# Self-attention scores in 32-row array tiles, and weighted sums in shared PSUM banks

## What was changed

The queries are no longer masked: a score product takes only the 32 rows of its head group from the rotated queries and the masked keys, and two groups are issued alternately into two banks (`score_pair`). Self-attention scores use banks 0, 1, 2 and 5, in pairs. The weighted sums of self attention claim a shared bank (`pv_0` to `pv_3` in `MISC`) in place of bank 5. The fourth context-key projection goes to bank 3 and stands ahead of the first scores, and its ScalarE copies ahead of the first exponential.

```diff
 MISC = (["ln1_0", "k_0", "q_0", "k_1", "q_1", "ln1_1", "v_0", "cv_0", "cv_1", "k_2", "q_2", "v_1",
-         "k_3", "q_3", "cv_2", "cv_3", "wo_0", "ln2_0", "kx_4"]
-        + [f"xq_0_{i}" for i in range(HP)] + ["kx_5", "kx_6", "wo_1", "kx_7", "cv_4", "ln2_1"]
+         "k_3", "q_3", "pv_0", "cv_2", "pv_1", "cv_3", "wo_0", "pv_2", "ln2_0", "kx_4"]
+        + [f"xq_0_{i}" for i in range(HP)] + ["kx_5", "pv_3", "kx_6", "wo_1", "kx_7", "cv_4", "ln2_1"]
...
-        sbank = lambda u: bank[u % 3]
+        sbank = lambda u: bank[(0, 1, 2, 5)[u % 4]] if u < NU1 else bank[u % 3]
-        kxbank = lambda i: bank[min(3 + i, 5)]
+        kxbank = lambda i: bank[3 + i % 3]
...
-            mask_q(1)          # GpSimd; mask_q(2), mask_q(3) and VectorE's mask_q0() go too
...
+            copy_kx(3)         # ScalarE, ahead of its loop; was at j == 3
...
             def divide_ot(quad):
-                dve.wait_ge(pv_full, quad + 1)
-                link(nc.vector.reciprocal(rsum[:], pvb[:, QT:2 * QT]))
+                ps, free = misc_read(dve, f"pv_{quad}")
+                link(nc.vector.reciprocal(rsum[:], ps[:, QT:2 * QT]))
...
+            def score_pair(u):
+
+                quad, g = u // 4, u % 4
+                if u >= 4:
+                    pe.wait_ge(s_sub, u - 2)
+                if u == 2:
+                    pe.wait_ge(kx_free, 3)
+                if g == 0:
+                    pe.wait_ge(q_rotated, quad + 1)
+                    pe.wait_ge(k_masked, quad + 1)
+                for pp in range(2):
+                    for b2 in range(2):
+                        b, t = 4 * quad + 2 * pp + b2, (2 * pp + b2) * S
+                        for i in range(2):
+                            grp = slice(32 * (g + i), 32 * (g + i + 1))
+                            ins = mm(sbank(u + i)[b2 * S:(b2 + 1) * S, pp * HG * S:(pp + 1) * HG * S],
+                                     qr[grp, quad % 2, t:t + S], kM[grp, b].rearrange("p i t -> p (i t)"),
+                                     start=True, stop=True)
+                            if pp and b2:
+                                ins.then_inc(s_full, 1)
...
             def attend(quad):
-                if quad == 0:
-                    pe.wait_ge(kx_free, HP)
-                else:
-                    pe.wait_ge(pv_copied, quad)
+                ps, full = claim(f"pv_{quad}")
...
             queries_keys(1)
-            scores(0)
-            scores(1)
-            scores(2)
             context_keys(3)
+            score_pair(0)
+            score_pair(2)
             transpose_xn(1, 1)
-            scores(3)
...
-                if i + 4 < NU and not 12 <= i <= 19:
-                    scores(i + 4)
+                if i < 12 and i % 2:
+                    score_pair(i + 3)
```

More of the change, by code:

```diff
@@ L191, in decoder_layer @@
         k_rotated, q_rotated = sem("k_rotated"), sem("q_rotated")
-        q0_masked = sem("q0_masked")
-        q_masked = sem("q_masked")
         k_masked = sem("k_masked")
@@ L311, in inverse_std @@
                                         ALU.pow).then_inc(rstd_ready, 1)
[L313 to L318, removed]
             def mask_k(quad):
@@ L369, in _ @@
             nc.gpsimd.memset(PTx[:], 0.0).then_inc(zeroed, 1)
-            mask_q(1)
-            mask_q(2)
             mask_k(2)
@@ L374, in _ @@
                 split_chunk(c)
-            mask_q(3)
             mask_k(3)
@@ L467, in copy_t @@
                     if u >= NPT:
-                        act.wait_ge(pv_full, (u - NPT) // 4 + 1)
+                        b, n = misc(f"pv_{(u - NPT) // 4}")
+                        act.wait_ge(misc_full[b], n + 1)
                     nc.scalar.copy(PT[:, u % NPT, :], tbank(u)[:, :]).then_inc(t_copied, 1)
@@ L473, in copy_t @@
                     if u >= NU1 + 2:
-                        act.wait_ge(pv_full, 4 + u - 2 - NU1 + 1)
+                        act.wait_ge(pv_full, u - 2 - NU1 + 1)
                     src = tbank(u)[:, :].rearrange("p (c s) -> p c s", s=S)
@@ L490, in bias_ot @@
             def bias_ot(quad):
-                act.wait_ge(pv_copied, quad + 1)
+                b, n = misc(f"pv_{quad}")
+                act.wait_ge(misc_free[b], n + 1)
                 o = OT[:, quad * QT:(quad + 1) * QT]
@@ L496, in copy_xq @@
             def copy_xq(hf):
-                act.wait_ge(s_full, NU1 if hf else NU1 // 2)
                 for hp in range(HP):
@@ L502, in copy_otx @@
             def copy_otx(p):
-                act.wait_ge(pv_full, 4 + p + 1)
+                act.wait_ge(pv_full, p + 1)
                 if p >= 2:
@@ L569, in _ @@
                     copy_t(j - 2)
-                if j == 3:
-                    copy_kx(3)
                 if j == 4:
@@ L668, in rotate @@
                         dve.wait_ge(k_masked, 1)
-                    if not k and quad == 3:
-                        dve.wait_ge(q_masked, 1)
+                    if not k and quad >= 2:
+                        dve.wait_ge(s_full, 4 * (quad - 1))
                     dst = (kr if k else qr)[:, quad % 2, :].rearrange("p (b s) -> p b s", s=S)
                     nc.vector.tensor_tensor(dst, t[:, 0], t[:, 1], ALU.add).then_inc(ready, 1)
[L674 to L680, removed]
             def mask_k1():
@@ L715, in divide_ot @@
                     dve.wait_ge(q_rotated, 4)
-                nc.vector.tensor_tensor(OT[:, quad * QT:(quad + 1) * QT], pvb[:, 0:QT], rsum[:],
-                                        ALU.mult).then_inc(pv_copied, 1)
-                dve.wait_ge(pv_copied, quad + 1)
+                nc.vector.tensor_tensor(OT[:, quad * QT:(quad + 1) * QT], ps[:, 0:QT], rsum[:],
+                                        ALU.mult).then_inc(free, 1)
+                b, n = misc(f"pv_{quad}")
+                dve.wait_ge(misc_free[b], n + 1)
             def add_x2(hf):
@@ L829, in _ @@
             rotate(0)
-            mask_q0()
             normalise(1, x_sb)
@@ L945, in context_keys @@
                     if i == 3:
-                        pe.wait_ge(kx_free, 3)
+                        pe.wait_ge(kx_free, 1)
                     ps, full = kxbank(i), kx_full
@@ L990, in context_values @@
                 mm(ps[:, :], ctxT_sb[:, p * P:(p + 1) * P], xwv_sb[:, :], start=True, stop=True).then_inc(full, 1)
-            def scores(u):
[L993 to L996, removed]
-                    if quad == 0:
-                        pe.wait_ge(q0_masked, g + 1)
-                    else:
[L1000 to L1024, removed]
@@ new lines, in scores @@
+            def scores(u):
+                pe.wait_ge(s_sub, u - 2)
+                p = u - NU1
+                if p % TPH == 0:
+                    for hp in range(HP - 2, HP):
+                        b, n = misc(f"xq_{p // TPH}_{hp}")
+                        pe.wait_ge(misc_free[b], n + 1)
+                if p == TPH:
+                    for i in (2 * HP - 2, 2 * HP - 1):
+                        b, n = misc(f"kx_{i}")
+                        pe.wait_ge(misc_free[b], n + 1)
+                for hp in range(HP):
+                    for b2 in range(2):
+                        b = 2 * p + b2
+                        ins = mm(sbank(u)[b2 * S:(b2 + 1) * S, hp * P:(hp + 1) * P],
+                                 qx[:, hp, b * S:(b + 1) * S], kxM[:, hp, b].rearrange("p j t -> p (j t)"),
+                                 start=True, stop=True)
@@ L1031, in transpose_p @@
                     pe.wait_ge(p_ready, u - NU1 + 1)
-                if u < 2:
-                    pe.wait_ge(kx_free, u + 1)
+                if u == 0:
+                    pe.wait_ge(kx_free, HP)
                 if u >= 2:
@@ L1057, in attend @@
                                 ptg = PT[:, (4 * quad + g) % NPT, :].rearrange("p (c s) -> p c s", s=S)
-                                mm(pvb[32 * g:32 * (g + 1), col:col + S], VM[:, b2, tile, g, a, :],
+                                mm(ps[32 * g:32 * (g + 1), col:col + S], VM[:, b2, tile, g, a, :],
                                    ptg[:, (2 * pp + a) * 2 + b2, :], start=(a == 0), stop=(a == 1),
@@ L1063, in attend @@
                         ptg = PT[:, (4 * quad + g) % NPT, :].rearrange("p (q a t) -> p q a t", q=2, a=2)
-                        ins = mm(pvb[32 * g:32 * (g + 1), QT:2 * QT].rearrange("p (q t) -> p q t", q=2),
+                        ins = mm(ps[32 * g:32 * (g + 1), QT:2 * QT].rearrange("p (q t) -> p q t", q=2),
                                  ones_h[:, a, :], ptg[:, :, a, :], start=(a == 0), stop=(a == 1),
                                  skip_group_check=True)
-                ins.then_inc(pv_full, 1)
+                ins.then_inc(full, 1)
             def project_o(hf):
@@ L1091, in cross_attend @@
                 pe.wait_ge(t_copied, u + 1)
-                pe.wait_ge(pv_copied, 4 + p)
+                if p:
+                    pe.wait_ge(pv_copied, p)
                 b, n = misc(f"cv_{p}")
@@ L1107, in cross_project @@
                 ps, full = claim(f"xwo_{p}")
```

(4 more changed lines are left out.)

## The computation

```python
q = apply_rope(proj(x, Wq, bq), cos, sin) * scale      # B=16, H=16, S=64, head dim 8
k = apply_rope(proj(x, Wk, bk), cos, sin)
v = proj(x, Wv, bv)
attn = softmax(einsum('bhsd,bhtd->bhst', q, k), axis=-1)
out = einsum('bhst,bhtd->bhsd', attn, v)               # then Wo, bias, residual
# afterwards: x + cross_attention(layernorm(x), ctx), then x + experts(layernorm(x))
```

## Where the time went without the edit

| | us |
|---|---|
| time, median of 3 runs | 192.01 (191.16 to 194.23) |
| span of the profiled execution | 190.1 |
| TensorE matmul busy | 165.1 (87%) |
| VectorE busy | 134.7 (71%) |
| ScalarE busy | 115.7 (61%) |
| GpSimd busy | 81.8 (43%) |

### Profiler output for the unedited kernel

One profiled execution on the slowest core, in us unless ns is written; L12 is line 12 of the kernel. 1 busy time (PEld: TensorE's weight loads), 2 busy tenths in 40 slices (PEclk: granted clock), 3 DMA queues, 4 the chain that ended last, 5 costly groups with the idle time before them and its releaser, 6 DMA issues.

```text
span 190.1 us, 4163 instructions
## 1 busy us (share of the span) xinstructions
PE 165.1 (87%) x1599; PEld 103.2 (54%) x1599; DVE 134.7 (71%) x279; ACT 115.7 (61%) x227; POOL 81.8 (43%) x78
## 2 busy tenths in 40 slices
PE   7576985999999689849999799997998799999992
PEld 2134543665657346635757687653664566666661
DVE  3468998969989627986184554888787987556642
ACT  2148178795788385658779974653649344555450
POOL 1459560847445000763052440074443455544540
PEclk9999999999999999996999999999999999999997
DMA  5980000031221200100000000000000001000001
GB/s 143 304 280 0 0 2 3 0 84 56 59 58 57 78 0 3 59 14 2 10 0 3 2 3 0 0 5 0 0 3 2 0 3 38 17 0 3 2 3 55
DMA packets 6900, 6.43 MB, mean 34 GB/s; under 512 B 736, under 2 KB 5312, under 8 KB 6880
## 3 DMA queue, kind: packets, MB, share of 16 engines
q1 hardware_dynamic: 6480, 5.63, 10.0%
q10 hardware_dynamic: 400, 0.53, 0.9%
HBM read 5.63 MB, written 0.52 MB: 32 GB/s over the span
## 4 chain that ended last, share of the span: by engine, by line
PE 53%; DVE 16%; ACT 14%; issue 7%; POOL 5%; DMA 3%; POOLq 1%; DVEq 0%; ACTq 0%
PE bank L930 6%; PE bank L1006 6%; PE bank L932 6%; PE bank L931 6%; DVE xn_sb L638 4%; PE bank L1175 4%; PE bank L1037 4%; PE bank L1100 4%; ACT Vx L487 3%; PE bank L1110 3%; DMA x_sb<-x_dram 3%; PE bank L1179 2%; POOL rstd L310 2%; PE bank L1159 2%; ACT ex L460 2%
## 5 line engine op out<-in xcount | busy, mean ns | idle before, releaser
L339 POOL TENSOR_TENSOR qG<-qG 128x512 f16<-128x512 f32 (+1 forms) x26 | 30.1, 1157 | 38.4 <-ACT qG L527 38.3
L520 ACT ACTIVATE qG<-bank 128x512 f32<-128x512 f32 (+1 forms) x28 | 16.7, 597 | 24.4 <-PE bank L932 24.4
L798 DVE TENSOR_TENSOR qG<-bank,qG 128x512 f32<-128x512 f32 (+1 forms) x28 | 19.3, 690 | 13.0 <-PE bank L932 11.5
L695 DVE TENSOR_REDUCE mx<-bank 128x8 f32<-128x512 f32 x24 | 16.3, 680 | 6.1 <-PE bank L1022 4.5
L527 ACT CAST qG<-qG 128x512 f16<-128x512 f32 (+1 forms) x28 | 17.1, 612 | 5.5 <-DVE qG L802 3.5
L460 ACT ACTIVATE ex<-sh 128x512 f32<-128x512 f32 x24 | 15.2, 632 | 6.6 <-DVE sh L698 6.5
L1006 PE MATMUL bank<-kM,qG 128*64 128x256 f32 x128 | 16.9, 390 | 1.3 <-DVE qG L679 1.3
L1175 PEld LDWEIGHTS bank<-wd_sb,qG 128*128 128x128 f16 (+1 forms) x224 | 14.7, 98 | 6.2 <-ACT qG L527 0.7
L698 DVE TENSOR_TENSOR sh<-bank,mx 128x512 f32<-128x512 f32 x24 | 16.6, 692 | 1.6 <-ACT ex L460 0.8
L1175 PE MATMUL bank<-wd_sb,qG 128*128 128x128 f16 (+1 forms) x224 | 17.1, 219 | 0.6 <-ACT qG L527 0.6
L802 DVE TENSOR_TENSOR qG<-bank,qG 128x512 f32<-128x512 f32 x22 | 15.2, 692 | 0.7
(11 more groups left out here) (131 smaller groups left out, 380.7 us busy)
## 6 DMA issues: line engine op xcount, KB each, us to landing
stage<-w_gate_dram SPq DMA_DIRECT2D x3, 256.0 KB, 6.6
stage<-w_up_dram SPq DMA_DIRECT2D x3, 256.0 KB, 2.6
stage<-w_down_dram SPq DMA_DIRECT2D x3, 256.0 KB, 2.9
x_sb<-x_dram SPq DMA_DIRECT2D x2, 256.0 KB, 5.7
out_dram<-x_sb SPq DMA_DIRECT2D x2, 256.0 KB, 2.3
ctxT_sb<-ctxT_dram ACTq DMA_DIRECT2D x1, 384.0 KB, 4.7
sel_sb<-selector_dram SPq DMA_DIRECT2D x1, 352.0 KB, 6.4
qG<-attn_w_dram SPq DMA_DIRECT2D x1, 320.0 KB, 5.9
```

Of the source, the lines that this page charges most:

```text
L339: nc.gpsimd.tensor_tensor(hs[0:r, u % 2, 1, :], hh[0:r, u % 2, :], hs[0:r, u % 2, 0, :], ALU.subtract).then_inc(h_lo, 1)
L520: nc.scalar.activation(sg[0:r, u % 2, :], gbank(u)[0:r, :], ACT.Silu).then_inc(sg_ready, 1)
L695: link(nc.vector.reduce_max(mx[:, u % 2, :], v, AX.X))
L798: nc.vector.tensor_tensor(dst, ubank(u)[0:r, :], sg[0:r, u % 2, :], ALU.mult).then_inc(hu_ready, 1)
```

## Timing with the edit

Change in run time: +5.3%.

The changed kernel took 202.96 us (median of 4, 201.59 to 204.21) beside 192.72 us for the kernel before: a ratio of 1.053, 95% interval 1.0467 to 1.0593. It is slower by about 10 us, more than three times what was forecast.

What follows compares the result with a forecast made beforehand. From 44 to 56 us TensorE looked like the limit, with VectorE busy for 11.56 of 12.00 us. Start -1.3, middle about +1 net, bank +3.25: some 3 us slower, 195.0 us, range 191.0 to 197.8.

Steps and rivals of the forecast that it cites:

- the middle of self attention: Stretch up to the second normalisation: VectorE starving for scores eats the gains; about +1 us net.
- two gaps of 1 to 1.5 us: VectorE starves twice, as scores 12 and 13 follow the second weighted sum, 14 and 15 the output projection.
- the gains: Paired scores save some 6 us of TensorE between 32 and 56 us; VectorE's gaps allow at most about 3 us.
- the gain of 1.3 us at the start: Four query masks leave VectorE ahead of the first scores (2.46 us), part going to the fourth key projection: about 1.3 us gained.
- From the first cross scores to the end: A dense chain follows the first cross scores, so nothing absorbs the slip ahead of them; no size given.
- One smaller term: First weighted sum, in a shared bank, must wait for the fourth group's key rotation; costs little, no size given.
- The bank: Fifth context-key projection waits behind the third division in one shared bank; it and the first cross scores slip about 3.25 us.
- Two units' scores in 32-row tiles: If four array tiles run together, a pair takes about as long as one unit's scores, 1.01 us.

Runs made afterwards that it cites:

- both losses removed: Changed kernel with each score pair one loop step earlier and the third and fourth weighted sums in bank 5: 192.21 us, ratio 1.0003.

## Review

### Why the prediction had the direction right and the size wrong

**Main cause.** The changed kernel issues its score pairs at a place in TensorE's order where they queue behind a weighted sum and a projection that wait for VectorE and ScalarE, and VectorE, nearly full before (busy for 11.56 of 12.00 us in the middle), starves. Issuing each pair one loop step earlier, and nothing else, brought the kernel from 202.96 to 194.19 us (ratio to the kernel before 1.053 and 1.0079). That is 8.8 of about 10 us. With the last two weighted sums in a bank of their own, the same move was worth 8.3 us (200.54 to 192.21 us).

**How it works.** The scores of unit 12 stood ahead of the second weighted sum before, and behind it after; those of unit 14 stood ahead of the output projection, and behind it after. (The prediction names scores 12 to 15; 13 and 15 stood behind already.) The sum waited 0.40 us for a copy of ScalarE and then worked for 2 us; the projection waited 2.74 us for VectorE's division and ScalarE's bias. TensorE runs its list in order, so scores that had only to be issued stood in line, and VectorE had nothing to subtract: idle 1.66, 1.47 and 2.80 us ahead of scores 8, 12 and 14. With earlier pairs no wait stands ahead of scores 12 and 14.

**The step that failed: the middle of self attention.** It was put at about 1 us net lost: two gaps of 1 to 1.5 us against the gains. With the gain of 1.3 us at the start, the second normalisation should have come 0.3 us earlier than before. It came 5.16 us later. From there to the first cross scores 3.25 us were forecast and 4.56 us came. From the first cross scores to the end both kernels take 119.2 us, as forecast. So about 5.5 of the missing 6.8 us were lost ahead of the normalisation. The two gaps were named correctly, as a mechanism; the term was too small for three reasons:
- A third gap, of 1.66 us ahead of scores 8, was not seen. The maximum of scores 7 came 1.10 us earlier than before, that of scores 8 came 0.50 us later: the gain made up to there was gone.
- VectorE's last add of the fourth rotation took 1.43 us in place of 0.48 us, beside a multiply of GpSimd, and was not in the sum.
- The gap ahead of the output projection, and so ahead of scores 14, was 2.80 us. With matmuls put into the waits, so that the clock stayed full, the two gaps that were named took 1.63 and 1.83 us, a little over the forecast.

One smaller term stays open. The first weighted sum was said to wait at little cost for the fourth rotation. It waited 2.40 us, since TensorE now came to it sooner, and its products then took 1.94 us in place of 1.10. VectorE idled only 0.20 us ahead of the next scores; what the wait adds to the later gaps is not shown.

**The start.** A gain of 1.3 us was forecast for leaving out the query masks; the first maximum came 0.5 us earlier (20.23 against 20.75 us), and at scores 4 the two kernels were level (33.84 and 33.86 us). In this profile TensorE's first projections ran at a clock of 0.50 to 15 us (1.00 before), and the first rotation came 0.4 us later. A VectorE normalisation beside GpSimd's memsets took 1.86 us in place of 1.10, but the first maximum still waited 0.75 us for TensorE behind it.

**The bank.** The projection of the fifth context keys was expected to slip by 3.25 us behind the third division in a shared bank, and was called the clearest loss. It waited 3.15 us. With only the weighted sums moved to the shared banks, the kernel before went from 193.09 to 197.55 us (ratio 1.0218), because the matmuls behind that wait also ran at a lower clock. The mechanism and the wait were right; the clock was missing from the term, and it was not the largest loss.

**The clock was left out of the sum altogether.** After the longer waits the granted clock fell: 0.26 us of matmul from 56 to 59 us, then a mean of 0.65 from 59 to 63 us; a wait of 3.15 us, then 0.50 from 73 to 76 us. A score pair of 1.09 us took 1.98 us between 59 and 63 us. With products nobody reads put into the waits the clock stayed at 1.00 there, and the time fell from 202.96 to 199.95 us. So the clock is some 3 us of the loss. The Trainium skill, "TensorE: Matmul & The Clock Gate", Part 1, says that the throttled state is the default and activity releases it; the trace agrees, with 0.65 after the idle stretch and 1.00 once it was filled.

**These parts overlap and cannot be added.** The order was worth 8.8 us and the shared banks alone 4.5 us, together more than the loss. A gap costs twice, as waiting and as clock, and the earlier pairs also took away the slow add.

**What was right.** Two units' scores in 32-row tiles take 1.09 us, against 1.01 us for one unit before. The direction was right, but mostly for a cause that was put at 1 us. The Trainium skill, "TensorEngine Tiling (Array Packing)", Performance Considerations, says that after a faster TensorE the emptying of PSUM may become the bottleneck; here VectorE, which empties the scores, was already busy for 11.56 of 12.00 us before the change, and no run got below the kernel before.

**What stays open.** What the 32-row tiles and the missing masks are worth by themselves was not run. With both losses removed the kernel equals the one before (ratio 1.0003, 0.9957 to 1.0049), with a new wait of 3.57 us in it.

### What to carry to other kernels

When an operation in an in-order queue gets cheaper, ask first where it stands: issued even one step later, behind something that waits, it can starve its reader, and that can cost more than it saves, as here. When a result moves into a shared buffer, walk the list of claims and find who now waits for which reader. And waits of TensorE can cost more than their length, as the 3 us of the clock did here: add the clock to every wait that the new order opens, from rows of the same kernel at the lower level.

### What the runs showed of the hardware

VectorE's last add of the fourth rotation (128x256, both inputs in SBUF) took 1.43 us in the kernel after, beside GpSimd's multiply of the keys, and 0.42 us alone in the same kernel. With the query masks gone, that multiply started earlier, at 44.38 us, and ran 1.89 us; the add ended just behind it:
```profile
44.38 1.89 POOL L314 TENSOR_TENSOR kM<-qkr,consts_sb 128x1024 f32<-128x1024 f32 x1 [0.82 <-DVE qkr L660]
45.12 1.43 DVE L660 TENSOR_TENSOR qkr<-t 128x256 f32<-128x256 f32 x1
```
The Trainium skill, "SBUF — State Buffer", Who interferes with whom, says that a VectorE instruction with two SBUF inputs contends with a GpSimd instruction that reads SBUF, and the second to issue blocks; these rows agree. In the kernel with earlier pairs the multiply began only at 46.62 us, behind a weight multiply of GpSimd and behind the start of the add, and the add took 0.49 us. So it was the new timing, and not the missing masks as such, that cost VectorE about 1 us.
